# Adjacency reads issued between the writes to a pair table

## The edit

The indirect read of a column's adjacency values (into `adj_got`) moves from the second loop, where it stood behind the read of the table, into the first loop, where it stands behind the write of the same column and ahead of the wait for that write. The second loop keeps the reads of the table alone. Semaphores, addresses and the waits of VectorE stay as they are.

```diff
             pool.wait_ge(consts, 17)
+            adj_flat = a["adj"].rearrange("i (j o) -> (i j) o", o=1)
             for t in range(ET):
                 if t:
                     pool.wait_ge(t_out, 16 * t)
                 nc.gpsimd.indirect_dma_start(
                     out=t_dram, out_offset=bass.IndirectOffsetOnAxis(ap=tidx[:, t:t + 1], axis=0),
                     in_=eid[:, t:t + 1], in_offset=None).then_inc(t_out, 16)
+                nc.gpsimd.indirect_dma_start(
+                    out=adj_got[:, t:t + 1], out_offset=None, in_=adj_flat,
+                    in_offset=bass.IndirectOffsetOnAxis(ap=fn_i[:, t:t + 1], axis=0)).then_inc(aj_in, 16)
             pool.wait_ge(t_out, 16 * ET)
-            adj_flat = a["adj"].rearrange("i (j o) -> (i j) o", o=1)
             for t in range(ET):
                 nc.gpsimd.indirect_dma_start(
                     out=t_got[:, t:t + 1], out_offset=None, in_=t_dram,
                     in_offset=bass.IndirectOffsetOnAxis(ap=tidx[:, t:t + 1], axis=0)).then_inc(t_in, 16)
-                nc.gpsimd.indirect_dma_start(
-                    out=adj_got[:, t:t + 1], out_offset=None, in_=adj_flat,
-                    in_offset=bass.IndirectOffsetOnAxis(ap=fn_i[:, t:t + 1], axis=0)).then_inc(aj_in, 16)
```

## The program it belongs to

```python
x = layernorm(x + gat(x, adj, W, a1, a2, W1, b1, W2, b2, W3, b3, W4, b4))   # 2048 x 512, 8 heads
q = (x[sub] @ Wq.T + bq).reshape(-1, 8, 64)        # sub, obj: the columns of rel_pair_index
k = (x[obj] @ Wk.T + bk).reshape(-1, 8, 64)
att = ((q * k).sum(-1) / 8).T
scores = zeros((8, n, n)).at[:, sub, obj].set(att)
scores = where(adj == 0, -inf, scores).at[:, di, di].set(1e-07)
x = layernorm(x + (softmax(scores, axis=2).sum(axis=0) / 8) @ x)
```

## Where the time went without the edit

| what | us |
|---|---|
| median of 3 runs | 1170.95 (1170.93 to 1173.93) |
| the profiled execution: its own time | 1171.2 |
| its span | 1169.5 |
| TensorE busy | 1074.7 (92%) |
| VectorE busy | 849.5 (73%) |
| GpSimd busy | 628.2 (54%) |
| attention products end, in the span | 567.9 |

### Profiler output for the unedited kernel

One profiled execution on the slowest core, in us unless ns is written; L12 is line 12 of the kernel. 1 busy time (PEld: TensorE's weight loads), 2 busy tenths in 40 slices (PEclk: granted clock), 3 DMA queues, 4 the chain that ended last, 5 costly groups with the idle time before them and its releaser, 6 DMA issues.

```text
span 1169.5 us, 13201 instructions
## 1 busy us (share of the span) xinstructions
PE 1074.7 (92%) x3679; PEld 504.5 (43%) x3679; DVE 849.5 (73%) x1473; ACT 323.5 (28%) x513; POOL 628.2 (54%) x581
## 2 busy tenths in 40 slices
PE   6998999999999999999878899987999998968990
PEld 3554454444444444444333344433444443544440
DVE  3844898999999999999375655556877775157776
ACT  1366552120121002000148333331111112043442
POOL 1012233443478888878627774026777777057750
PEclk9998999999999999999989999998999999968995
DMA  8655322111110111110220133236888887457753
GB/s 250 261 195 182 131 92 63 28 29 32 32 28 28 28 28 28 32 38 22 82 71 3 37 109 114 108 121 185 265 272 265 269 263 216 144 175 206 213 163 144
DMA packets 73932, 144.72 MB, mean 124 GB/s; under 512 B 27054, under 2 KB 28283, under 8 KB 71323
## 3 DMA queue, kind: packets, MB, share of 16 engines
q1 hardware_dynamic: 43898, 79.98, 20.4%
q0 software_dynamic: 29408, 63.08, 18.6%
q10 hardware_dynamic: 576, 1.05, 0.3%
HBM read 126.73 MB, written 17.33 MB: 123 GB/s over the span
## 4 chain that ended last, share of the span: by engine, by line
POOL 28%; PE 28%; DMA 24%; issue 11%; DVE 8%; SPq 1%; ACT 1%; DVEq 0%; ACTq 0%; POOLq 0%
DMA t_dram<-eid,tidx 21%; PE ps L807 9%; POOL t_got L561 9%; POOL ef L564 9%; PE ps L955 7%; POOL arena L586 6%; PE ps L830 4%; POOL arena L593 4%; DVE junk L1286 2%; PE ps L790 2%; PE ps L758 1%; PE ps L942 1%; DMA arena<-k_dram,srt 1%; DVE stats L1681 1%; PE ps L782 1%
## 5 line engine op out<-in xcount | busy, mean ns | idle before, releaser
L750 PE MATMUL ps<-arena 128*128 128x512 f32 x768 | 329.8, 592 | 0.0
L1401 DVE SCALAR_TENSOR_TENSOR arena<-arena,q_col,adjT 128x512 f32<-128x512 f32 x384 | 279.4, 749 | 26.3 <-PE ps L750 3.2
L750 PEld LDWEIGHTS ps<-arena 128*128 128x128 f32 x768 | 145.9, 190 | 183.7 <-issue 117.8
L555 POOL DMA_INDIRECT t_dram<-eid,tidx x80 | 92.4, 1155 | 227.2 <-DMA t_dram<-eid,tidx 167.6
L830 PE MATMUL ps<-U,adjT 128*128 128x512 bf16 x512 | 155.7, 386 | 4.2 <-ACT adjT L1197 4.2
L586 POOL DMA_INDIRECT arena<-k_dram,srt x94 | 95.2, 1012 | 88.4 <-DMA k_dram<-arena 60.1
L735 PE MATMUL ps<-arena 128*128 128x512 f32 x256 | 115.0, 603 | 3.2 <-DVE arena L1386 3.2
L561 POOL DMA_INDIRECT t_got<-t_dram,tidx x80 | 104.0, 1301 | 25.5 <-issue 24.1
L564 POOL DMA_INDIRECT ef<-in_adj,fn_i x80 | 101.7, 1271 | 25.3 <-issue 25.3
L571 POOL DMA_INDIRECT s_dram<-pay,addr x80 | 87.4, 1092 | 50.7 <-DVE addr L1455 26.7
L807 PE MATMUL ps<-WT,arena 128*128 128x512 f32 x256 | 112.6, 593 | 1.6 <-ACT arena L1144 1.6
(11 more groups left out here) (293 smaller groups left out, 1292.3 us busy)
## 6 DMA issues: line engine op xcount, KB each, us to landing
arena<-in_adj SPq DMA_DIRECT2D x16, 1024.0 KB, 4.9
arena<-q_dram SPq DMA_DIRECT2D x43, 256.0 KB, 3.8
arena<-r_dram SPq DMA_DIRECT2D x30, 256.0 KB, 3.3
adjT<-f_dram SPq DMA_DIRECT2D x4, 1280.0 KB, 10.4
den<-rden_dram SPq DMA_DIRECT2D x32, 128.0 KB, 3.0
U<-in_x SPq DMA_DIRECT2D x2, 2048.0 KB, 9.3
x_dram<-arena SPq DMA_DIRECT2D x16, 256.0 KB, 2.1
q_dram<-arena SPq DMA_DIRECT2D x16, 256.0 KB, 2.0
```

Source lines behind the costliest of these rows:

```text
L555: nc.gpsimd.indirect_dma_start(out=t_dram, out_offset=bass.IndirectOffsetOnAxis(ap=tidx[:, t:t + 1], axis=0), in_=eid[:, t:t + 1], in_offs ...
L750: mm(ps[:, 2 * v + u, :], Us[u][:, j, :], Pw[j % NP_BUF], start=(j == 0), stop=(j == NT - 1)).then_inc(P_free, 1)
L1401: v.scalar_tensor_tensor(out=Pw[j % NP_BUF], in0=r_b[u], scalar=q_col[:, j, ds(hp * 2 + u, 1)], in1=adjT[:, j, ds(b * BLK, BLK)], op0=ALU.max,
```

## Measured

Run time went down by 0.78%.

The changed kernel took 1161.74 us (median of 4 runs, 1160.69 to 1162.41) against 1170.94 us of the kernel before (also 4 runs, 1169.96 to 1173.93). The ratio is 0.9922, with a 95% interval of 0.9895 to 0.995: 9.2 us less. The profiled execution has a span of 1160.7 us, before 1169.5 us.

What follows compares the result with a forecast made beforehand. The prediction took TensorE's 10.25 us wait for VectorE's pair counts, held up by the last adjacency reads, as the bound: 1170.95 - 10.25 = 1160.7 us. With some of 1.8 us perhaps returning, it predicted 1159.5 us, between 1156 and 1163.5.

Steps and rivals of the forecast that it cites:

- TensorE's idle time of 10.25 us: TensorE between its first dense products and VectorE's pair counts: pairs counted near 580.1 us, so the idle 10.25 us gone.
- a read fits into a write's wait: GpSimd's table writes: a 1.59 us read mostly fits a 2.1 us wait; if all fit, GpSimd is done 127 us earlier.
- only 11.5 us of the saving count: VectorE's wait for the last adjacency values: it needs only 11.5 us of GpSimd's 127 us; the rest buys nothing.
- The rival: GpSimd's writes also wait for reads' landings: 6.05 us a pair, about 1272 us; chance of slower 0.04.
- The slower dense products behind the gap: TensorE's 32 dense products behind the gap took 15.71 us against 13.90 ahead; some of these 1.8 us may return.
- all other stages move along unchanged: Later stages hang on TensorE's or VectorE's chain and should move along with the gain.

## Review

### Why the prediction was right

The forecast was 1159.5 us, between 1156 and 1163.5; 1161.74 us was measured.

**The main cause.** TensorE's idle time of 10.25 us between its dense products, in which it waited for the counts of the pairs, is gone. VectorE could not count before the last adjacency value had landed at 584.2 us; now all reads are in before its last reciprocal at 573.3 us. With only 12 of the 80 reads moved the last values were also there in time, and the kernel took 1160.92 us, as with all 80. With all 80 moved, and 68 reads that nobody uses put behind them so that the last landing came at 585 us again, it took 1172.79 us. So it is the time of that landing that counts, not how many reads are hidden.

**That a read fits into a write's wait: right, nearly.** The forecast let a read of 1.59 us mostly fit into a write's wait of 2.1 us. If none fitted, nothing would move, and if all did, 127 us of GpSimd's time would be saved. From the first write to the first read of the table GpSimd took 343.5 - 63.3 = 280.2 us for 80 pairs of write and read, against 324.9 - 63.4 = 261.5 us for the 80 writes alone. The reads' 127 us thus cost 18.7 us. The last read of the table was issued 577.8 - 470.6 = 107.2 us earlier; the forecast had all reads done near 500 us. The Trainium skill (DMA: Bandwidth & Descriptors, section "Anatomy of one DMA — SWDGE (gpsimd) path") puts a fixed cost of about 2.0 us on a DMA issued from GpSimd, most of it the receipt of the write. The trace of the kernel before agrees in the size: a write landed 2.1 us after its issue at the least and 2.5 us in the median; which part of it is the receipt, no run here shows. The 18.7 us for 80 reads show that such waits can be filled by transfers that do not hang on the write.

**That only 11.5 us of the saving count: right.** Of the 107 us, VectorE could use its wait of 11.47 us and TensorE its wait of 10.25 us. With 4 reads moved a part of both waits stayed (4.78 and 3.44 us) in the one execution traced, of 1166.83 us.

**The rival, that each write would wait for a read's landing too (6.05 us for a pair of write and read, a time of about 1272 us): did not happen.** A pair took 280.2 / 80 = 3.50 us, and the writes' waits for one another fell from 167.6 to 42.9 us.

**The slower dense products behind the gap: the forecast gave back some of their 1.8 us; all but 0.1 us came back.** The view by stretches shows TensorE's granted clock in this stage (columns: busy us of TensorE, its weight loads, VectorE, ScalarE, GpSimd, each with its count; clock, DMA share, GB/s). Before:

```profile
569.00:593.00 24.00, 13.75 (x35) 6.30 (x33) 8.26 (x22) 3.49 (x5) 8.56 (x9) 0.86 0.30 99
```

After:

```profile
569.00:593.00 24.00, 24.00 (x60) 10.89 (x59) 17.05 (x36) 13.50 (x17) 0.00 (x0) 1.00 0.30 99
```

The clock's mean over this stretch was 0.86 with the wait and 1.00 without it. From 592 to 595 us, when the products began again behind the wait, 0.50 was granted, the lower of the two levels (1.2 GHz); after the change it was 1.00 in the same time. The longest of the 64 dense products fell from 1201 ns, twice the median of 592 ns, to 676 ns. The Trainium skill (TensorE: Matmul & The Clock Gate, section "What's actually happening") tells of a gate with two levels that falls after idleness; the trace agrees.

**The sum.** From the first dense product to the end of the second 32, the stage took 592.89 + 15.71 - 567.87 = 40.73 us before and 582.86 + 13.98 - 568.77 = 28.07 us after: 12.66 us less. It is 28.07 us with 12 reads moved, 33.49 us with 4, and 41.12 us with the 68 reads added. Of the 12.66 us, 8.8 us are left in the span. The forecast counted 1170.95 - 1159.5 = 11.45 us, 10.25 us of it for the wait, and let all other stages move along unchanged. So the stage gained 1.2 us more than forecast, and the other stages lost 3.9 us that the forecast put at nothing; that the two misses partly cancel is luck. The attention products already ended 0.90 us later (568.77 against 567.87). Of that, 0.64 us was there by the 21st us of the trace, before GpSimd wrote its first column at 63 us, and so is not of the change. Another 2.1 us went in the gathers of the second layer. The view of their line, before and then after (durations in ns, first and last start in us):

```profile
L586 POOL DMA_INDIRECT arena<-k_dram,srt x94: 949/953/2502, 780.2 to 976.7; - x94
```

```profile
L586 POOL DMA_INDIRECT arena<-k_dram,srt x94: 950/957/2503, 768.5 to 967.1; - x94
```

From first to last issue they took 196.5 us before and 198.6 us after; with 12 reads moved 197.6, with 4 moved 198.4, with the 68 reads added 196.3. Whether that hangs on the change or is chance, five traces of one execution each cannot tell; it stays open. So does the remaining 0.8 us.

### What to carry to other kernels

Where writes must wait for each other's landing, the issuing engine can send independent transfers in between: here 80 reads of 127 us cost 18.7 us. But price the move at the wait that ends last, not at the time saved on the engine: 107 us saved on GpSimd were worth the 10.25 us that TensorE waited and the 1.73 us that its clock lost at that wait, of which 9.2 us were left in the time, and 12 of the 80 reads bought as much as all of them. Where 68 added reads moved the last landing back, nothing of the gain was left.

### What the runs showed of the hardware

The time that GpSimd needs to issue an indirect read varied while VectorE ran its attention operations, and was short and even once these had ended. With 68 reads added, the timeline of GpSimd shows issues of the same form while VectorE ran them (two tensors in SBUF, 0.75 us each) and after the last of them, which ended at 565.8 us:

```profile
548.17 1.41 POOL L569 DMA_INDIRECT spare<-in_adj,fn_i  x1 [0.30 <-issue]
549.88 1.41 POOL L569 DMA_INDIRECT spare<-in_adj,fn_i  x1 [0.30 <-issue]
...
560.85 1.62 POOL L569 DMA_INDIRECT spare<-in_adj,fn_i  x1 [0.30 <-issue]
562.77 1.02 POOL L569 DMA_INDIRECT spare<-in_adj,fn_i  x1 [0.30 <-issue]
564.09 1.02 POOL L569 DMA_INDIRECT spare<-in_adj,fn_i  x1 [0.30 <-issue]
...
566.94 0.95 POOL L569 DMA_INDIRECT spare<-in_adj,fn_i  x1 [0.30 <-issue]
568.20 0.95 POOL L569 DMA_INDIRECT spare<-in_adj,fn_i  x1 [0.30 <-issue]
```

From 548 us on they took 1.02 to 1.62 us, most often 1.41 us, and 0.95 us each after 565.8 us. The Trainium skill (SBUF — State Buffer, section "Who interferes with whom") says that a VectorE instruction with two inputs in SBUF contends with a GpSimd instruction that reads SBUF. The longer issues would fit that; the two of 1.02 us, with VectorE in the same operations, show that not every issue is held up. No run here changed VectorE's operations alone, so the cause is not shown, nor whether the issue of an indirect read is an instruction of that kind.

A wait of TensorE of 3.44 us, with 4 reads moved, cost its clock nearly as much as one of 10.25 us: the 32 products behind it took 15.68 us and 15.71 us, against 13.98 us without a wait. Behind the wait of 3.44 us the granted clock was 0.50 from 585.6 to 588.6 us.
